# Other token shares for the four roles of an attention and feed-forward layer on eight cores

### Which function is being tuned?

```python
x = L0_attn_x                       # (2, 4096, 4096) f32
xn = layernorm(x)
# attention: 32 query heads, 8 key/value heads, 128 wide, rope, causal
qkv = xn @ w_qkv.T
q, k, v = split(qkv)                # k, v repeated for 4 query heads each
q, k = rope(q), rope(k)
p = softmax(causal(q @ k.T / sqrt(128)))
attn = (p @ v) @ w_o.T
# feed-forward: one matrix, a bias and two low-rank terms (rank 32; A, B chosen by gate)
ffn = xn @ kernel + bias + (xn @ A_eff.T) @ B_eff.T + (xn @ A_shared.T) @ B_shared.T
return x + attn + ffn
```

### What does the change do?

The first role gets 1408 tokens in place of 1440, and the third 864 in place of 832; the second keeps 1088 and begins 32 tokens earlier; the fourth is as before. The first role's share now ends at 11 x 128, so that it has 11 full tiles and no narrow one, and 11 key tiles in place of 12. The second role's tiles were 96, seven of 128, and 96 tokens; they are eight of 128 and one of 64, over the same 20 key tiles. The third role's were 32, six of 128, and 32; they are 64, six of 128, and 32, over the same 27 key tiles. The first role's output rounds of 736 and 704 tokens become two of 704.

```diff
-NTOK = 1440
+NTOK = 1408
 KB = 1024
-ROLES = ((0, 1440), (1440, 2528), (2528, 3360), (3360, 4096))
+ROLES = ((0, 1408), (1408, 2496), (2496, 3360), (3360, 4096))
...
-        self.rounds = [(0, 736), (736, self.NT)] if no == 0 else [(0, self.NT)]
+        self.rounds = [(0, 704), (704, self.NT)] if no == 0 else [(0, self.NT)]
```

### What did one profiled run look like?

How to read it: one execution, slowest core, us unless ns; L and a number is a source line. 1 busy time by engine, 2 the same in 40 slices (tenths; PEclk the granted TensorE clock), 3 DMA queues, 4 the chain that set the end, 5 groups by cost and what they waited for, 6 DMA issues and landing times.

```text
span 2693.7 us, 39955 instructions; the slowest of 8 cores (2614.7 to 2693.7 us)
## 1 busy us (share of the span) xinstructions
PE 2596.6 (96%) x15046; PEld 1465.6 (54%) x15046; DVE 872.0 (32%) x1425; ACT 553.9 (21%) x819; POOL 125.7 (5%) x232
## 2 busy tenths in 40 slices
PE   5999999999999999999689999999999999999998
PEld 2645544444444444444346666666666666666665
DVE  1234263657677675767570000000000000000000
ACT  2100000444444444444450000000000000000000
POOL 1000000000000000000000000000000000000000
PEclk9999999999999999999899999999999999999999
DMA  9988486633333443323748777777768877776773
GB/s 161 172 180 165 66 168 124 127 59 69 52 74 69 76 79 60 69 51 74 121 89 203 149 141 143 142 138 146 142 138 193 178 141 149 143 151 136 155 141 71
DMA packets 219481, 330.42 MB, mean 123 GB/s; under 512 B 130528, under 2 KB 184416, under 8 KB 194656
## 3 DMA queue, kind: packets, MB, share of 16 engines
q0 software_dynamic: 42976, 219.58, 48.0%
q1 hardware_dynamic: 176288, 108.00, 14.1%
HBM read 493.60 MB, written 41.68 MB: 199 GB/s over the span
## 4 chain that ended last, share of the span: by engine, by line
PE 91%; DMA 3%; issue 2%; DVE 2%; SPq 1%; ACT 0%; DVEq 0%; POOL 0%; ACTq 0%; another core or an unknown queue 0%; POOLq 0%
PE pt L905 45%; PE pt L759 23%; PE pt L717 6%; PE pt L699 5%; PE pt L792 4%; PE pt L857 4%; DMA wk<-wk 1%; PE pt L869 1%; DMA sc_a<-aout 1%; SPq L603 1%; DMA r_attnT<-sc_a 1%; PE pt L912 1%; PE pt L813 1%; DVE rinv L1167 1%; PE pt L656 0%
## 5 line engine op out<-in xcount | busy, mean ns | idle before, releaser
L759 PE MATMUL pt<-r_xn,wqb 128*128 128x512 bf16 (+1 forms) x3072 | 658.0, 369 | 0.1
L905 PE MATMUL pt<-r_attnT,wr 128*128 128x352 bf16 (+1 forms) x4096 | 636.7, 316 | 3.2 <-DMA r_attnT<-sc_a 3.2
L905 PE MATMUL pt<-r_xn,wr 128*128 128x352 bf16 (+1 forms) x4096 | 636.0, 316 | 0.0
L905 PEld LDWEIGHTS pt<-r_attnT,wr 128*128 128x128 bf16 x4096 | 401.2, 98 | 228.2 <-issue 3.5
L905 PEld LDWEIGHTS pt<-r_xn,wr 128*128 128x128 bf16 x4096 | 401.0, 98 | 225.6 <-issue 0.9
L759 PEld LDWEIGHTS pt<-r_xn,wqb 128*128 128x128 bf16 x3072 | 302.8, 99 | 333.9 <-issue 13.7
L1204 DVE TENSOR_TENSOR res<-osum,res 128x352 f32<-128x352 f32 (+1 forms) x128 | 63.1, 533 | 1212.7 <-ACT osum L1362 1212.4
L1167 DVE RECIPROCAL rinv<-rinv 128x128 f32<-128x128 f32 (+1 forms) x384 | 317.6, 871 | 76.5 <-ACT rinv L1328 64.9
L1338 ACT ACTIVATE r_pb<-pt 128x1024 bf16<-128x1024 f32 (+2 forms) x336 | 292.8, 878 | 156.2 <-PE pt L792 114.0
L1362 ACT ACTIVATE osum<-pt,bias_s 128x352 f32<-128x352 f32 (+1 forms) x128 | 64.7, 557 | 1211.9 <-PE pt L912 1211.9
L792 PE MATMUL pt<-r_qb,r_kb 128*128 128x512 bf16 (+1 forms) x624 | 176.8, 359 | 21.5 <-ACT r_pb L1338 18.3
(11 more groups left out here) (103 smaller groups left out, 960.5 us busy)
## 6 DMA issues: line engine op xcount, KB each, us to landing
wr<-kern POOLq DMA_DIRECT2D x64, 1024.0 KB, 8.8
wr<-wo POOLq DMA_DIRECT2D x64, 1024.0 KB, 9.5
wqb<-wq POOLq DMA_DIRECT2D x32, 1024.0 KB, 9.9
res<-xo SPq DMA_DIRECT2D x96, 176.0 KB, 8.1
out<-res SPq DMA_DIRECT2D x96, 176.0 KB, 8.2
xt<-xtok SPq DMA_DIRECT2D x48, 256.0 KB, 3.8
r_xn<-xo POOLq DMA_DIRECT2D x8, 1440.0 KB, 13.9
sc_a<-aout SPq DMA_DIRECT2D x88, 128.0 KB, 2.8
```

What stands on the lines that cost most here:

```text
L759: mm = t.matmul(bank[:, 0:wide(c)], wqb[slot][:, dc, :], xn[:, dc, cols(c)], start=(dc == 0), stop=(dc == 31))
L905: mm = t.matmul(obank[r % 8][:, 0:a1 - a0], wr[R.pslot[w % 4]][:, dc, :], rhs, start=(m == 0 and dc == 0), stop=False)
```

### How long did it take before?

| what | us |
|---|---|
| median of 3 runs | 2701.49 (2699.68 to 2928.16) |
| profiled execution, its time | 2695.31 |
| profiled execution, span of the slowest core | 2693.7 |
| TensorE matmuls busy, slowest core | 2596.6 (96%) |
| VectorE busy | 872.0 (32%) |
| ScalarE busy | 553.9 (21%) |

### Did it help?

The edit saved 1.0% of the run time.

The kernel with the change takes 2669.48 and 2670.52 us, against 2693.6 to 2701.49 us before: a ratio of 0.9895, 95% interval 0.9859 to 0.9931. Before, the slowest was a core of the first role.

A forecast was written before the change was run, and what follows sets the result against it. The slowest core sets the time, each role priced by TensorE matmul columns: the third role, from 2615.9 us plus columns and its wider tile less filled waits, ends at 2664; plus 7 us from span to time gives 2671 us, range 2657 to 2686.

The forecast's parts named there:

- the third role's span: Slowest core after the change: 32 more tokens and a wider first tile, ending between 2658 and 2677 us, likeliest 2664.
- the distance from span to time: Whole kernel: timed runs were taken to lie 7 us above the longest span.
- The price per column: All roles' TensorE matmuls: 0.42 ns per column, from 512-column V matmuls of 217 ns; 32 tokens cost 41 us.
- The third role's wider tile: Third role's first tile, 128 to 256 columns: 17 us matmuls, 2 us row sums, up to 18 us of waits filled.
- The rival that did not come: Third role's 80 enlarged steps each wait 0.83 us more for exponentials, 66 us; time 2750; slower by over 2%: 0.03.
- the narrow tile: First role's attention: removing this tile saves 13.2 us of scores and about as much of value products, 26 us.
- the key tile: First role: one fewer saves 64 V matmuls, 14 us, and 128 columns of 256 K matmuls, 14 us.
- the columns of 32 tokens: First role's Q and output matmuls: 32 columns fewer in each of 3072 groups, saving 41 us.
- The second and fourth roles: Other cores: second role some 6 us less through its new tiles, 2644 us; fourth untouched at 2643, a floor.

### Why was the prediction right, and where a term of it was wrong?

**The main cause of the outcome.** The time fell by 1.1%, 2700 to 2670 us, because the slowest core changed: the first role, which had set the end at 2693.7 us, fell to 2621.5, and the third, which got 32 tokens, rose from 2615.9 to 2666.6 and sets it now. The gain is the distance from the old slowest to the new slowest, not what the first role saved. Each half was run by itself. With the first role's cut alone (32 tokens computed by nobody) the third stayed at 2615.8 and the kernel took 2655.0 us, the end set by the second role's 2653.2. With the third's growth alone it rose to 2668.3 while the first stayed at 2694.8. So the rise is the third role's own work; the company of the other cores' new shares has no part in it that these runs show.

**How near the forecast was, and the luck in it.** 2671 us were forecast and 2669.48 and 2670.52 measured. The forecast put the third role's span at 2664 us and added 7 us for the distance from span to time. The span came out at 2667.9 us, so that term was 4 us low; the distance in one execution was 1.6 us (2669.48 against 2667.9; before, 2695.31 against 2693.7), so that term was 5 us high. The 7 us had come from setting the median of the timed runs, 2701.49, beside the span of another execution, whose own time was 2695.31. The two errors cancelled. With the distance set right the forecast would have been 2666 us, and the measured time would still have lain well inside the range.

**The price per column: right.** The forecast took 0.42 ns per matmul column from V matmuls of 512 columns, 217 ns each. The third role's two output groups grew by 26.7 us for 2048 x 32 columns more, which is 26.7 / 65536 = 0.41 ns each, and its Q products by 13.6 us for half as many; 40.3 us together, with 41 forecast. The granted clock of that output stage was 1.00 in every full stretch of 100 us, that is the level of 2.4 GHz. The Trainium skill, "TensorE: Matmul & The Clock Gate", section "Step-by-step: what each phase is for", says that a stream of matmuls takes in one column per cycle; an estimate from that at 2.4 GHz is 0.417 ns per column, and the 0.41 ns of the trace agrees.

**The third role's wider tile: right on columns, wrong on waits.** Its first tile went from 128 to 256 columns: 17 us of scores and value products and 2 us of row sums were forecast, 16.2 and 2.0 measured. But the forecast held that the wider tile could fill up to 18 us of the 42.2 us that scores waited for the exponentials, and in effect counted 12, on the assumption that all of these waits lay in the two narrow tiles, at the two ends of the share. Split by shape, core 6 before (scores; the idle time before them comes last):

```profile
L792 PE MATMUL pt<-r_qb,r_kb 128*128 128x512 bf16 x1096 | 330.6, 379 | 24.8 <-ACT r_pb L1338 21.9 <-issue 0.2
...
L792 PE MATMUL pt<-r_qb,r_kb 128*128 128x128 bf16 x376 | 52.3, 221 | 21.6 <-ACT r_pb L1338 20.3 <-ACT eo L1289 1.2
```

and after:

```profile
L792 PE MATMUL pt<-r_qb,r_kb 128*128 128x512 bf16 x1096 | 330.4, 379 | 23.4 <-ACT r_pb L1338 21.2
...
L792 PE MATMUL pt<-r_qb,r_kb 128*128 128x256 bf16 x160 | 30.3, 272 | 2.7 <-ACT r_pb L1338 1.6 <-ACT eo L1289 1.2
L792 PE MATMUL pt<-r_qb,r_kb 128*128 128x128 bf16 x216 | 30.0, 219 | 16.0 <-ACT r_pb L1338 16.0
```

Half of the waits (21.9 us) stood before full-width scores and stayed. Of the 20.3 us before 128-column scores, 16.0 stand before the other narrow tile, which still has 128 columns. Followed step by step, the trace before has 4.6 us of these waits at the tile that grew and 15.7 at the other; at the tile that grew they fell to 1.6. All this could have been read before the change. The core's span came out within 4 us of the forecast all the same, and part of that is luck: matmul time rose by 58.5 us, with 60 forecast, and idle time fell by 7.9 us, of which only 3.5 were waits for the exponentials.

**The rival that did not come.** The forecast's way to a slower kernel was one more average wait for the exponentials, 0.83 us, in each of the 80 steps that got wider, 66 us together. The 256-column scores of those steps waited 1.6 us in all.

**The first role: the columns hold, the narrow tile and the key tile were mis-sized.** 95 us were forecast for it: 41 for the columns of 32 tokens, 26 for the narrow tile and 28 for the key tile. 72.2 came on core 4, 66.2 on core 0. Its span varies by some 8 us either way from one execution to the next, which is less than what is missing. With 32 tokens cut at its front, so that the narrow tile and 12 key tiles stay, it fell by 38.0 us, which agrees with the 41 of the columns. The other 54 us, the narrow tile and the key tile, brought 34.2. The step that failed is that this term was priced by matmuls alone, as if what runs between them stayed as it was. A smaller error is in the 26 us: they add the busy times of scores and value products, and the busy times of groups whose matmuls alternate overlap (on core 4 before, the output matmuls of `w_o` have 631.5 us in one shape and 319.6 in another, but 636.7 together). Counted so that no moment counts twice, an estimate from the two traces, TensorE's time in scores and value products fell by 14 us, and with the row sums, which the forecast left out, by 17.

The larger part was given back. The Q products of the next head group go as fillers into all steps of the current one but the last six. Before, these six were the narrow tile's own; without it a head group has 36 steps and not 42, the last six belong to a full tile, and the 12 groups of Q products have 30 steps in place of 36, 2.5 each in place of 3. (The granted clock is no cause of the shortfall: it rose from 0.988 to 0.992.) Matmul time fell by 88.7 us (2596.6 to 2507.9 busy), and idle time within the span rose by 16.5 (97.1 to 113.6). The Q products, which had waited 0.1 us, now wait 17.4 us for ScalarE to empty their bank. The chain around one of these waits, core 4 after (start, duration, what; us):

```profile
609.92 2.53 DVE rinv L1167 x3
...
613.22 0.70 DVE r_prs L1146
614.07 0.44 DVE r_pq L1154
...
614.67 0.69 DVE tt L963
615.36 0.61 DVE tt L965
616.05 0.49 ACT eo L1289
616.54 0.14 issue
616.68 2.76 PE pt L759 x16
```

VectorE is busy with a tile's reciprocals and a row-sum step; only then does it rotate the Q products already taken out of PSUM (L963, L965); ScalarE's next eviction (L1289) needs the buffer that this frees, and TensorE's next Q products need the bank that the eviction frees. With the groups spread over all 36 steps, 3 each again, this wait is gone and the first role ends at 2592.7 us, 101 below before and 29 below the kernel with the change. That shows that the placing of the Q products over the steps cost the missing 22 us and a little more. The run changes two things at once, the 2.5 steps and the six steps without fillers, and so does not tell them apart. The traces point to the first. Followed step by step through the seven head groups that carry Q products, TensorE on core 4 was idle for 19.4 us before and for 40.2 us after. In the last six steps and the step behind them it was idle for 18.5 us before and 11.7 after; in the other steps, the packed ones, for 0.9 before and 28.5 after. None of it changed the time, since the first role no longer sets the end.

**The second and fourth roles.** Forecast were 2644 and 2643 us, measured 2638.1 and 2644.6 (2642.6 and 2650.2 in the other batch row). Both stay below the third. In a run in which the second role had 32 tokens fewer, and its last tile was 64 tokens wide and not 96, it ended at 2592.0; the same prices gave 2590.

### What carries over to other kernels?

When work moves between cores that do not wait for each other, price it for the core that gives, the core that gets and the one that is third: the time changes only by the distance between the old longest span and the new one. The price of a few per cent of tokens is the columns of all stages at the back-to-back cost of a matmul, which the rows give to a tenth; waits are not saved in proportion, and have to be split by shape and by tile before any of them is counted as slack. Taking out a cheap piece of work can also move other work closer together, so that it waits for engines running behind: see what was spread by number of steps before you count the whole piece as won. And take the distance from span to time within one execution, not from two.

### What did the runs show that was not expected?

A core's mean granted clock does not tell its span by itself; it matters where the low stretch lies. The third role's same program ended at 2667.9 us with a clock of 0.998 and, in two other runs, at 2668.5 and 2668.8 us with 0.993. The low clock of those two lay in the first 50 us (0.76 and 0.80, against 1.00), in which TensorE was busy for only 24 us. The first role in the kernel before had most of its low stretches among the attention steps (on core 4, 0.97 and 0.98 in several stretches of 100 us, 0.89 from 1300 to 1400 us), and its clock and span moved together: it ended at 2685.3 us with 0.989 in one execution and at 2701.4 us with 0.985 in another. Which of the two brought the other about is not shown.
